# New ranks for three kinds of TensorE work in a planned attention and feed-forward kernel

### What does this kernel compute?

```python
# attention: 16 query heads, 4 key/value heads of 64 features, causal, rotary positions
q, k, v = x @ Wq + bq, x @ Wk + bk, x @ Wv + bv      # split into heads, rotary on q and k
scores = einsum('bhqd,bhkd->bhqk', q, k) / sqrt(64)
attn = softmax(where(causal, scores, -inf))
out = merge_heads(attn @ v) @ Wo + bo
# feed forward: W_real and W_imag unfolded from two small tensors each
out_real = xr @ W_real.T - xi @ W_imag.T + bias_real
out_imag = xr @ W_imag.T + xi @ W_real.T + bias_imag

x = x + layernorm(attention(layernorm(x)))
x = x + layernorm(feed_forward(layernorm(x)))
```

### Which lines change?

Three constants of `plan` are changed: the products with V rank at their tile +1.2 instead of +1.0, the output projection at +1.9 instead of +2.1, and the feed forward at +2.7 instead of +3.1. Scores stay at +1.0 and q, k, v at +0.0. No instruction is added, removed or resized.

```diff
@@ def plan(knobs=None):
-    kn = dict(c=0.0, s=1.0, a=1.0, e=2.1, f=3.1, sboost=0.0)
+    kn = dict(c=0.0, s=1.0, a=1.2, e=1.9, f=2.7, sboost=0.0)
```

### Where does the old version spend its time?

How to read it: one execution, slowest core, us unless ns; L and a number is a source line. 1 busy time by engine, 2 the same in 40 slices (tenths; PEclk the granted TensorE clock), 3 DMA queues, 4 the chain that set the end, 5 groups by cost and what they waited for, 6 DMA issues and landing times.

```text
span 1072.0 us, 28007 instructions; the slowest of 8 cores (1065.9 to 1072.0 us)
## 1 busy us (share of the span) xinstructions
PE 921.6 (86%) x8609; PEld 494.4 (46%) x8768; DVE 600.1 (56%) x1327; ACT 647.5 (60%) x713; POOL 510.2 (48%) x891
## 2 busy tenths in 40 slices
PE   0169998989899999999999999999899999998882
PEld 0134554445454545554554444555445455554441
DVE  2157877566654465346458788765554555453322
ACT  0104445647577777888872345676667787798850
POOL 9056776455543454344347676635453443332212
PEclk9999999999999999999999999999999999999986
DMA  8910111111110011001001111110110010000000
GB/s 182 156 18 1 61 41 41 41 41 42 40 41 21 21 41 41 21 22 41 22 21 61 61 40 41 41 42 27 55 41 21 22 41 21 22 2 22 21 20 20
DMA packets 12811, 42.22 MB, mean 39 GB/s; under 512 B 1600, under 2 KB 1760, under 8 KB 12672
## 3 DMA queue, kind: packets, MB, share of 16 engines
q1 hardware_dynamic: 9744, 34.22, 8.9%
q0 software_dynamic: 2928, 6.21, 3.8%
HBM read 29.85 MB, written 16.78 MB: 43 GB/s over the span
## 4 chain that ended last, share of the span: by engine, by line
PE 63%; DVE 12%; issue 10%; ACT 6%; POOL 5%; DMA 4%; DVEq 1%; POOLq 0%; ACTq 0%; SPq 0%
PE s_ps L650 16%; PE dn_ps L563 10%; PE dn_ps L668 10%; PE dn_ps L629 9%; PE dn_ps L587 8%; ACT e_s L887 5%; DMA bffnb<-bffn 4%; DVE st L829 1%; PE dn_ps L615 1%; PE dn_ps L560 1%; DVE x1f L763 1%; PE dn_ps L584 1%; DVE x1f L821 1%; PE dn_ps L626 1%; PE dn_ps L572 1%
## 5 line engine op out<-in xcount | busy, mean ns | idle before, releaser
L887 ACT ACTIVATE e_s<-s_ps,cbias 128x1024 bf16<-128x1024 f32 (+1 forms) x576 | 593.3, 1064 | 297.8 <-PE s_ps L650 266.3
L650 PE MATMUL s_ps<-qt_s,kt_s 128*128 128x512 bf16 x998 | 303.3, 378 | 21.7 <-ACT e_s L887 14.6
L668 PEld LDWEIGHTS dn_ps<-v_s,e_s 128*128 128x128 bf16 x4244 | 176.0, 97 | 141.5 <-issue 93.2
L668 PE MATMUL dn_ps<-v_s,e_s 128*128 128x65 bf16 x4244 | 200.8, 193 | 26.1 <-ACT e_s L887 14.1
L563 PE MATMUL dn_ps<-wqkv_s,xt_s 128*128 128x512 bf16 x667 | 190.1, 380 | 1.7 <-issue 0.4
L953 POOL TENSOR_SCALAR_AFFINE_SELECT e_s<-e_s 128x512 bf16<-128x512 bf16 x128 | 82.2, 642 | 168.2 <-ACT e_s L887 167.9
L587 PE MATMUL dn_ps<-wffn_s,x1t 128*128 128x512 bf16 x459 | 135.0, 384 | 0.4
L629 PE MATMUL dn_ps<-wo_s,ctxt 128*128 128x512 bf16 x474 | 132.2, 385 | 2.5 <-DVE ctxt L798 1.5
L946 POOL TENSOR_TENSOR rot<-pa,pb 128x256 bf16<-128x256 f32 (+1 forms) x96 | 70.4, 734 | 109.4 <-DVE pb L734 108.7
L650 PEld LDWEIGHTS s_ps<-qt_s,kt_s 128*128 128x128 bf16 x1088 | 80.0, 97 | 75.9 <-issue 53.9
L563 PEld LDWEIGHTS dn_ps<-wqkv_s,xt_s 128*128 128x128 bf16 x688 | 64.5, 98 | 62.2 <-issue 1.0
(11 more groups left out here) (126 smaller groups left out, 1031.7 us busy)
## 6 DMA issues: line engine op xcount, KB each, us to landing
xf<-x SPq DMA_DIRECT2D x32, 512.0 KB, 3.4
y<-x1f SPq DMA_DIRECT2D x32, 512.0 KB, 2.7
wqkv_s<-wqkv POOLq DMA_DIRECT2D x8, 384.0 KB, 25.4
wo_s<-wo POOLq DMA_DIRECT2D x8, 256.0 KB, 25.2
bqkvb<-bqkv POOLq DMA_DIRECT2D x1, 384.0 KB, 10.0
cos_s<-costab SPq DMA_DIRECT2D x1, 256.0 KB, 9.6
sin_s<-sintab SPq DMA_DIRECT2D x1, 256.0 KB, 15.4
bob<-bo POOLq DMA_DIRECT2D x1, 256.0 KB, 35.5
```

Source lines behind the costliest of these rows:

```text
L650: mm = t.matmul(ps[:, o + 512 * n:o + 512 * n + 512], ktv[:, j, kv_slot(g, blk)], qt[g % QT_BUFS][:, 4 * H * 128:(4 * H + 4) * 128], start ...
L668: mm = t.matmul(ps[:, o + h * 65:o + (h + 1) * 65], esb[:, es + (4 * n + h) * 128:es + (4 * n + h + 1) * 128], vsb[:, at:at + 65], start=( ...
L887: a.activation(out=esb[:, es:es + w], in_=ps[:, o:o + w], func=AF.Exp, scale=0.125, bias=cbias[g % 2][:, 0:1]).then_inc(a_e, 1)
```

### How long did it take before?

| | before |
|---|---|
| median of 3 runs | 1073.76 us (1072.21 to 1167.43) |
| the profiled execution | 1073.67 us, span of its slowest core 1072.0 us |
| TensorE matmuls busy | 921.6 us (86%) |
| ScalarE busy | 647.5 us (60%) |
| VectorE busy | 600.1 us (56%) |
| GpSimd busy | 510.2 us (48%) |
| share of TensorE in the chain that ended last | 63% |

### What was predicted before the run?

The prediction took TensorE to bound the middle of the run and a chain, left unchanged, its end. It summed 1073.8 - 10 (products' waits) + 4 (last tiles) to about 1068 us, range 1053 to 1083 us.

### What happened to the run time?

Change in run time: -0.56%.

The median fell from 1072.52 us to 1066.11 us (1065.34 to 1068.05 in six runs); the ratio is 0.9944, 95% interval 0.9931 to 0.9957.

The account below looks back on a forecast made before the run.

Parts of the forecast that it names:

- The products' waits of 12.0 and 5.4 us should mostly go; take 10 us off.: TensorE's waits before products with V, 12.0 us for the exponential and 5.4 us for the mask, mostly go: 10 us off.
- The earlier projection and feed forward leave less work to fill the last tiles; give back 4 us.: In the last tiles, where TensorE is idle already, less dense work is left to fill holes: about 4 us back.
- The 14.6 us on score banks should stay.: TensorE's wait for ScalarE to free a score bank, from 54 to 1018 us, was to stay at 14.6 us.
- The last chain stays.: At the end, projection from 1039.28 us and feed forward's transposes from 1055.32 us: no number changes that chain.
- The short tiles may lose 2 us each, as projection and feed forward now rank ahead of the next tile's q, k and v.: Strongest way to a slower run: ten short tiles get their next scores late, 2 us each, giving about 1088 us.

### Why was the prediction right in its time and wrong in its reasons?

The forecast was 1068 us, 1053 to 1083 us; the measured 1066.11 us is inside, and the forecast gain of 5.8 us is close to the measured 6.4 us. The sum behind it was wrong in what it credited, and that it came so near is luck: it credits 10 us to a move that alone costs 8.3 us, and gives back 4 us for two moves that alone gain 3.5 us.

**The main cause.** The kernel became faster because the feed forward was moved by 0.4 of a tile, so that it ranks clear ahead of the next tile's projection; only with that does the lag of the products with V pay. Before the change a tile's projection and the feed forward of the tile before had the same rank, tile + 2.1, and 157 of 576 projection matmuls stood between the first and the last matmul of a feed forward, mixed with it; after it 105 do. With the products alone moved back, 309 do, the two groups hold all four PSUM banks that they share with the products for 64.1 us of the run (39.5 us before), the products wait for a bank, and the kernel takes 1079.9 us. Adding the feed forward's move brings 1064.6 us; forbidding instead that a projection and a feed forward be under way at once, with their old constants, brings 1063.4 us.

**"The products' waits of 12.0 and 5.4 us should mostly go; take 10 us off."** They went, to 1.0 and 0.6 us. The step that failed is the next one, that this is worth 10 us by itself. With the products alone moved, those waits fell to 4.6 us in all, and the kernel was 8.3 us slower; with exponentials planned 0.5 us later they went too, and it was 23.0 us slower. What TensorE no longer waited for there, it waited for elsewhere: for ScalarE to free a score bank 20.8 and 32.5 us in those two kernels, where it was 14.6 us. The credit was not wrong everywhere. Counting as lost the time of a stretch beyond TensorE's own work in it, the products' move alone brings tiles 25 to 31, the longest, from 33.7 us lost to 29.5 us; but it brings tiles 16 to 24, the short ones, from 22.6 us to 37.6 us.

**"The earlier projection and feed forward leave less work to fill the last tiles; give back 4 us."** Wrong in sign. Tiles 25 to 31 lose 27.0 us after the change and lost 33.7 us before. Most of that is the products' lag, but with the projection and the feed forward moved alone they lose 32.2 us, still less than before, and that kernel takes 1068.1 us, 3.5 us faster than before. The prediction looked at each constant against the scores and never set the constants of projection and feed forward beside each other, a whole tile apart. Of the two moves the feed forward's is the one that helps: added to the products' move, it alone gives 1064.6 us, and the projection's alone 1088.0 us.

**"The 14.6 us on score banks should stay."** They became 18.3 us, so roughly yes in the whole change. But this wait is no constant: with the products moved it is 7.5 us without mixing and 25.1 us with most of it. In the one place followed in detail, in the kernel with the products alone moved, TensorE had only scores left while the products had no bank, and waited 0.82 and 0.41 us for ScalarE between them.

**"The last chain stays."** Right: from the last tile's final reciprocal to the end it is 35.9 us before and 35.3 us after.

**"The short tiles may lose 2 us each, as projection and feed forward now rank ahead of the next tile's q, k and v."** Of the loss a part came: tiles 16 to 24 lose 6.0 us more than before, 0.7 us each. The reason misreads the ranks: the q, k and v of the next tile rank at most at tile + 1.7 and stay ahead of the projection at +1.9 and the feed forward at +2.7; the ones now passed are those of the tile two further on (+2.0), by the projection, and three further on (+3.0), by the feed forward. Whether their delay costs anything was not tested; mixed matmuls in tiles 15 to 23 rose from 19 to 36 there, and without any mixing the same tiles lose 19.5 us, less than before.

What stays open: neither the rule against a projection and a feed forward at once nor the feed forward's move alone was run with the products at +1.0, so how much the lag adds to the 1063.4 and 1064.6 us isn't separated. From 1068.1 us (without the products' move) to 1066.1 us (with it) it is about 2 us, and the two intervals just touch. Exponentials planned later gave 14.7 us more than the products alone at +1.2, with about as many mixed matmuls (305 and 309); mixing doesn't explain that difference, of which 10 us lie in tiles 1 to 15. And by which way mixing costs most, all four banks taken at once or single banks held long, is not settled: in the slowest kernel with the products at +1.2 all four are taken for 33.0 us only, against 64.1 us with the products alone moved.

### What carries over to other kernels?

When several kinds of work are ranked by tile plus a constant, set the constants beside each other, not only against the main work: two that differ by about a whole tile compete between neighbouring tiles, and here the two groups then mixed, ended late and held their banks. A tie is not needed for it: with the projection 0.2 of a tile ahead they mixed more than at equal rank (397 matmuls against 309), and with the feed forward 0.2 ahead far less (105).

A wait that disappears is a gain only if the sum of waits falls. Here the products' waits went in six variants, three of them faster and three slower; all waits of TensorE from 54 to 1018 us added up to 65.5 us before, to 53.1 to 58.6 us in the four faster kernels and to 67.7 to 82.1 us in the three slower ones. Before a set of constants is credited, run each alone; here the products' move gave +8.3 us, the other two -3.5 us, and all three -6.4 us.

An order that is planned ahead also has a forecast in it. `plan` returns the time at which its played run ends: 986.7 us before, 976.8 us with the change, 990.9 us with the products alone moved. It is 80 to 90 us below the measured times, but it puts all eight kernels in the order of their measured times, so it would have told that the products' move alone loses.

### What was unexpected of the hardware?

The clock of TensorE fell where the order left holes. With the products alone at +1.2, TensorE was busy 8.21 of 10 us, and in the 10 us that followed the granted clock was 0.84 on average: from 694 to 697 us it was 0.50, the lower of its two levels (1.2 of 2.4 GHz). The windows of that kernel, columns as in the table of engines (TensorE, weight loads, VectorE, ScalarE, GpSimd, clock, DMA share, GB/s):

```profile
684.00:694.00 10.00, 8.21 (x67) 3.72 (x66) 4.31 (x10) 9.43 (x12) 4.28 (x10) 0.99 0.00 1
694.00:704.00 10.00, 9.33 (x134) 6.98 (x132) 8.50 (x20) 6.83 (x8) 5.95 (x12) 0.84 0.30 109
```

No gap in that stretch that the trace puts down to a wait was over 0.82 us. A second fall in that kernel lies near 773 us, and by the mean clocks each cost an estimated 1.7 us at most (10 us at 0.84, or 20 us at 0.91). The kernels before and after the change have no such fall between 54 and 1000 us. The Trainium skill, "TensorE: Matmul & The Clock Gate", Part 1, has the array fall to 1.2 GHz when it is idle and return to 2.4 GHz when it works; the 0.50 in this trace fits the lower of them, but TensorE had not stood still ahead of it, with 8.21 us busy of 10 us. The fastest kernel, the one without mixing, has falls too: from 314 to 324 us, with a single wait of 3.51 us for VectorE among them, the clock was 0.69.

How little it takes for one engine's delay to come back to it also showed. TensorE's products waited for VectorE's sum, which waited for TensorE's own projection. The Trainium skill, "Trainium Architecture — The Big Picture", Inside one NeuronCore, says that each engine has its own instruction stream and that they meet only through semaphores; the trace agrees in that VectorE stood 2.61 us ahead of one projection's statistics (33.9 us of such waits over nine tiles), with the rest of its list behind it.
